# One block for both graph layers of a GNN kernel: weights, counts and features fetched across layer boundaries, feed-forward weights turned inside it, fewer steps in the quantisation chain

## The chip, the cores and the metric

The kernel runs on one core of one Trainium2 chip. The metric is the device time of one execution in microseconds (us); less is better. A core has TensorE (PE in the profile; its weight loads are PEld), VectorE (DVE), ScalarE (ACT), GpSimd (POOL) and SyncE (SP, which here only issues DMAs). The engines run on their own and meet at semaphores; each engine takes its instructions strictly in the order in which they are written.

## The reference, cut to what matters

A chain of four layers over 1250 rows of 1024 values (10 tiles of 128 rows), each adding to x: graph attention, a mixture of eight experts, a two-layer graph network, and a feed-forward layer with fake quantisation. The change touches the last two.

```python
# graph network, twice (relu between); src, dst: 41,250 edges
agg = segment_sum(h[src], dst); mean = agg / max(deg, 1)
h = h @ W_self + mean @ W_neigh + b
# feed-forward: weights quantised in blocks of 32 to 4 bits, activations to 16 bits by their global maximum
def act_qdq(x):
    scale = max(max(abs(x)) / 32767, 1e-12)
    return clip(round(x / scale), -32768, 32767) * scale
x = act_qdq(layernorm(x))
up = act_qdq(x @ lpbq_dequant(w_up).T)
gate = act_qdq(x @ lpbq_dequant(w_gate).T)
sig = clip(round(sigmoid(gate) * 65536), 0, 65535) / 65536
gate = act_qdq(gate * sig)
o = act_qdq(gate * up)
out = o @ lpbq_dequant(w_down).T
```

## The kernel before, in words

Everything is float32. A product of high precision is three PE products of rounded parts: each operand is split into a high part (ACT copies it) and a low part (DVE subtracts), and `products` (L160) multiplies high x high, high x low and low x high. Each 128x1024 result from 1024 inner values so takes 8 x 3 x 2 = 48 matmuls of 512 columns.

The graph layers use (mean of h) @ W_neigh = mean of (h @ W_neigh). Each layer n is two phases, and each phase is a block of its own, in which every engine starts only after the block before is over and all its DMAs have landed:

- `neighbour_phase` n: h @ W_neigh for all ten tiles, kept in SBUF in two parts (`nodes`, "neighbours" in the profile). For n = 0 the tile is first made here: x1 (loaded) plus the gathered expert row, layer norm, turned by PE (8 transposes), split, stored to `nodes_t_dram`. For n = 1 the turned features are loaded, and DVE quantises the nine 128x1024 tiles of feed-forward weights beside the products (L1486 to L1492, seven operations each).
- `aggregate_phase` n: for every tile the counts matrix times all kept neighbour rows (`add_up`, 40 matmuls, L1740), h @ W_self (`own`, 48 matmuls), mean and sum on DVE; layer 0 ends in relu, a turn (L1758) and a store; layer 1 adds x2, measures the norm (`finish`) and stores x3.

Each phase first loads its weight matrix by `Split`: eight 512 KB loads, ACT high part (L146), DVE low part (L151). In an aggregate phase DVE stands first at `dve.wait_ge(s_bias, 16)`.

`feed_forward_phase` loads the quantised weights, turns them tile by tile (L1994, split by L1955 and L1893), then per tile of x: norm and quantise (`norm`, four DVE operations), turn (L2007), split, 48 matmuls of 384 columns (L2017). Then comes a chain in which PE has almost nothing to do: `scale_of` finds a global maximum (DVE, a PE transpose, DVE, a PE broadcast, DVE), `quantised` is three whole-array DVE operations (L1775 to L1777), for gate, up, sig, gate*sig and gate*up. Last, per tile: `quantise_o`, turn (L2033), 18 matmuls (L2044), add x3, store.

The order on each engine is set by `pipeline(eng, T, stages)`: at step s every stage (f, lag) is issued for tile s - lag, in the order of the list; the middle steps are a loop of two tiles, the first and last are written out.

## Time and profile before

| | us |
|---|---|
| median of 3 runs (1799.04 to 1800.76) | 1800.38 |
| the profiled execution | 1792.49 |
| its span, first to last instruction | 1790.7 |

The profile is of one execution, which was 0.4% shorter than the median. Busy time is per engine; the view of stretches gives it between two moments, with the granted TensorE clock (1.00 is 2.4 GHz, 0.50 is 1.2 GHz; the clock is at either level, and a number between is a mean over the stretch), the busy share of the DMA engines and what they moved. The phases touched here run from about 797 us (the end of the experts) to the end.

| stretch (us) | what |
|---|---|
| 796 to 955.2 | `neighbour_phase` 0 |
| 955.2 to 1177.6 | `aggregate_phase` 0 |
| 1177.6 to 1312.7 | `neighbour_phase` 1 |
| 1312.7 to 1538.2 | `aggregate_phase` 1 |
| 1538.2 to 1790.7 | `feed_forward_phase` |

### The profile page before, as it was taken

What the parts mean: (1) busy time and instruction counts of PE and PEld (TensorE: products, weight loads), DVE (VectorE), ACT (ScalarE), POOL (GpSimd) and SP (SyncE); (2) the same over time, 40 slices, a digit from 0 to 9 for tenths busy, and PEclk for the clock granted to TensorE, in tenths of its full rate; (3) what the DMA queues carried; (4) which work ended last, traced back from release to release, by engine and by line L of the source; (5) the groups of instructions that cost most, each with busy time, mean ns of one, the idle gap of its engine ahead of it and who ended that gap; (6) DMA issues with size and microseconds to landing.
All of it is one profiled execution on the core that took longest, in us unless ns stands there. A gap on an engine that the chain in (4) does not pass through costs nothing. (4 is left out here: it accounts for less than half of the span.)

```text
span 1790.7 us, 20174 instructions
## 1 busy us (share of the span) xinstructions
PE 1425.6 (80%) x6444; PEld 1106.8 (62%) x6445; DVE 834.5 (47%) x1111; ACT 493.7 (28%) x911; POOL 114.1 (6%) x130
## 2 busy tenths in 40 slices
PE   5778748988623999974997999959949999679528
PEld 3566637777522444433885888847838888569517
DVE  7777756777520122215542322233645444355575
ACT  3998843444323211112112111120011000122100
POOL 2111111111020000000100000000000000000000
PEclk9988879989655999996998999979979999779759
DMA  5122122422196444747645334345355333410002
GB/s 172 37 59 60 40 59 75 139 100 87 64 287 220 152 169 183 270 165 257 215 184 178 120 123 139 116 188 199 111 198 208 127 134 120 190 57 0 0 0 114
DMA packets 85296, 237.89 MB, mean 133 GB/s; under 512 B 9085, under 2 KB 35729, under 8 KB 77935
## 3 DMA queue, kind: packets, MB, share of 16 engines
q1 hardware_dynamic: 78095, 212.63, 33.9%
q10 hardware_dynamic: 3648, 12.92, 2.1%
q0 software_dynamic: 3488, 11.54, 2.0%
q8 instruction: 32, 0.52, 0.1%
q14 instruction: 33, 0.27, 0.0%
HBM read 161.68 MB, written 75.39 MB: 132 GB/s over the span
## 5 line engine op out<-in xcount | busy, mean ns | idle before, releaser
L168 PE MATMUL neighbour_ps_out<-w_sage,neighbour_feat_t 128*128 128x512 f32 x960 | 227.3, 398 | 19.1 <-DVE w_sage L151 16.1
L168 PE MATMUL aggregate_ps_own<-w_sage,aggregate_feat_t 128*128 128x512 f32 x960 | 221.7, 390 | 0.0
L168 PEld LDWEIGHTS neighbour_ps_out<-w_sage,neighbour_feat_t 128*128 128x128 f32 x960 | 183.8, 193 | 58.9 <-issue 16.5
L1740 PE MATMUL aggregate_ps_sum<-neighbours,aggregate_counts 128*128 128x512 f32 x800 | 189.4, 396 | 35.8 <-DVE aggregate_counts_rest L1683 35.8
L168 PEld LDWEIGHTS aggregate_ps_own<-w_sage,aggregate_feat_t 128*128 128x128 f32 x960 | 179.6, 188 | 36.8
L1740 PEld LDWEIGHTS aggregate_ps_sum<-neighbours,aggregate_counts 128*128 128x128 f32 x800 | 153.3, 192 | 68.9 <-DVE aggregate_counts_rest L1683 36.7
L168 PE MATMUL attend_ps_h<-hidden,attend_weights 128*128 128x512 f32 x600 | 152.5, 416 | 6.3 <-DVE attend_weights L806 6.3
L566 ACT ACTIVATE gh_steps<-gh_iota,gh_step_at 128x128 f16<-128x128 f16 x500 | 148.7, 391 | 13.6 <-issue 13.6
L168 PEld LDWEIGHTS attend_ps_h<-hidden,attend_weights 128*128 128x128 f32 x600 | 119.5, 201 | 35.5 <-DVE attend_weights L806 6.5
L168 PE MATMUL gh_ps_h<-w_gnn,gh_normed_t 128*128 128x512 f32 x480 | 132.8, 431 | 8.1 <-POOL w_gnn L352 2.9
L168 PEld LDWEIGHTS gh_ps_h<-w_gnn,gh_normed_t 128*128 128x128 f32 x480 | 97.6, 210 | 30.2 <-POOL w_gnn L352 4.1
L490 DVE SCALAR_TENSOR_TENSOR gh_row_hot<-gh_row_t,col_id 128x640 f16<-128x640 f32 x100 | 77.4, 836 | 46.8 <-issue 46.8
L1695 DVE TENSOR_TENSOR aggregate_work<-aggregate_work,aggregate_ps_own 128x1024 f32<-128x1024 f32 x20 | 24.4, 1221 | 148.3 <-PE aggregate_ps_own L168 148.3
L1308 PE MATMUL expert_ps_y<-expert_w_t,expert_hidden_t 128*128 x192 | 88.8, 605 | 0.0
L1288 PE MATMUL expert_ps_hidden<-expert_w_t,expert_rows_t 128*128 x192 | 87.5, 609 | 0.0
L1164 DVE TENSOR_TENSOR expert_b_t<-expert_b_raw,expert_b_t 1x512 fp32r<-1x512 f32 x12 | 8.2, 680 | 170.1 <-ACT expert_b_t L1205 170.1
L2017 PE MATMUL ffn_ps_gate_up<-ffn_w_t,ffn_normed_t 128*128 128x384 f32 x480 | 86.5, 338 | 0.0
L2017 PEld LDWEIGHTS ffn_ps_gate_up<-ffn_w_t,ffn_normed_t 128*128 128x128 f32 x480 | 83.9, 190 | 0.0
L646 PE MATMUL gh_ps_win<-gh_steps,gh_row_hot 128*128 128x128 f16 x500 | 39.2, 245 | 43.2 <-DVE gh_row_hot L490 29.8
L1474 DVE TENSOR_TENSOR neighbours<-neighbour_ps_out,neighbours 128x1024 f32 (+1 forms) x20 | 24.5, 1225 | 92.1 <-ACT neighbours L1519 91.7
L646 PEld LDWEIGHTS gh_ps_win<-gh_steps,gh_row_hot 128*128 128x128 f16 x500 | 35.2, 111 | 49.0 <-DVE gh_row_hot L490 32.7
L1690 DVE SCALAR_TENSOR_TENSOR aggregate_work<-aggregate_ps_sum,deg,aggregate_bias_rows 128x1024 f32<-128x1024 f32 x20 | 25.7, 1284 | 84.0 <-PE aggregate_ps_sum L1740 83.9
(304 smaller groups left out, 1682.0 us busy)
## 6 DMA issues: line engine op xcount, KB each, us to landing
expert_w_t<-in_L_ffn_W SPq DMA_DIRECT2D x16, 2048.0 KB, 10.1
aggregate_feat_t<-nodes_t_dram SPq DMA_DIRECT2D x20, 1024.0 KB, 6.3
aggregate_counts_raw<-turned_dram SPq DMA_DIRECT2D x20, 640.0 KB, 4.0
nodes_t_dram<-neighbour_feat_t SPq DMA_DIRECT2D x10, 1024.0 KB, 4.6
nodes_t_dram<-aggregate_out_t SPq DMA_DIRECT2D x10, 1024.0 KB, 8.4
neighbour_feat_t<-nodes_t_dram SPq DMA_DIRECT2D x10, 1024.0 KB, 4.9
aggregate_work<-in_L_gnn_W_self SPq DMA_DIRECT2D x16, 512.0 KB, 5.7
counts_dram<-gh_kept SPq DMA_DIRECT2D x25, 256.0 KB, 2.4
```

The costliest lines, as they stand in the source:

```text
L168: last = pe.matmul(out[:, a:b], left(l, k), right(r, k)[:, a:b], start=start and n == 0, stop=stop and n == 2)
L490: last = dve.scalar_tensor_tensor(row_hot[:, slot, j], row_t[:, ds(los[j] + DEEP * i, DEEP)].unsqueeze(2).broadcast_to(here), float(-P * ( ...
L566: last = act.activation(steps[:, slot, j, c, :], iota16[:], ACT.Sign, bias=step_at[:, ds(los[j] + DEEP * i + c, 1)])
L646: last = pe.matmul(ps_win[:, slot, j * P:(j + 1) * P], row_hot[:, slot, j, c, :], steps[:, slot, j, c, :], start=False, stop=False, skip_g ...
L1164: dve.tensor_tensor(b1_t[:, p, 1, :], b1_raw[:], b1_t[:, p, 0, :].bitcast(F32), ALU.subtract).then_inc(s_b1, 1)
L1288: last = pe.matmul(ps_hidden[:], rows_t[:, p, k, :], w[:, 0, k, :], start=False, stop=(k == K - 1))
L1308: last = pe.matmul(ps_y[:, p, a:a + HALF], hidden_t[:, k, :], w[:, 0, k, a:a + HALF], start=False, stop=(k == KM - 1))
L1474: dve.tensor_tensor(flat(nodes[:, ds(t, 1), 1, :]), ps_out[:, p, :], flat(nodes[:, ds(t, 1), 0, :]).bitcast(F32), ALU.subtract).then_inc(s ...
L1690: dve.scalar_tensor_tensor(work[:, 0, :], ps_sum[:], g.deg[:, ds(t, 1)], bias_rows[:], ALU.mult, ALU.add).then_inc(s_mean, 1)
L1695: dve.tensor_tensor(work[:, 0, :], work[:, 0, :], ps_own[:], ALU.add).then_inc(s_out, 1)
L1740: last_mm = pe.matmul(ps_sum[:, a:a + HALF], left[:, j, :], nodes[:, j, r, a:a + HALF], start=start, stop=stop)
L2017: last = pe.matmul(ps_gate_up[:, p, side, 0:I], normed_t[:, p, l, k, :], weight(r, side, k), start=(k == 0 and n == 0), stop=(k == K - 1 a ...
```

## The change

`neighbour_phase` and `aggregate_phase` go; `sage_phase` does both layers in one block, all written out without loops. Its PE work is four sweeps `multiply(m, t)`, m = 0 to 3 (W_neigh0, W_self0, W_neigh1, W_self1), with `add_up` between as before; `ps_own` has two buffers for all sweeps. Buffers share addresses over time. The expert and attention parts are as before.

- A weight row block k of the next matrix is split as soon as the last tile of the sweep has used block k (`s_w_used`); three buffers (four at first) are loaded ahead.
- Counts and features of a next sweep are issued before the sweep before is over.
- In sweep 0 the turn of tile t+1 stands in the middle of the product of tile t.
- In sweep 2 the nine feed-forward weight tiles are loaded one by one (`source`, two buffers), quantised by the same seven operations, turned by PE inside the products (`turn_w`), split in two halves (`turned_w`) and stored in both parts to `w_turned_dram`.
- `feed_forward_phase` loads the turned, split weights (9 MB in place of 4.5 MB) and turns none.
- Quantisation: the lower clip is left out and the upper too, except for sig, so `norm` has three operations and a whole array two; gate and up share one maximum step; gate and sig are worked in halves; ACT scales and rounds sig; the ACT table for the sigmoid is asked for at the block's start.

```diff
+def sage_phase(nc, g, w_sources, biases, w, nodes, ffn_sources):
+    EARLY, LATE = 4, 3
...
+            def store_turned_w(i):
+                for h in (0, 1):
+                    sp.wait_ge(s_turned_w, 2 * i + h + 1)
+                    col = i * D + h * HALF
+                    sp.dma_start(g.w_turned_dram[:, :, col:col + HALF], turned_w[h][:].bitcast(F32)).then_inc(s_turned_w_out[h], 16)
...
+            load_x1(0)
+            for i in range(EARLY):
+                load_w(i)
+            load_x1(1)
+            for i in range(EARLY, K):
+                load_w(i)
...
+            for t in range(T - 1):
+                if t >= 2:
+                    store_turned_w(t - 2)
+                    load_source(t)
+                load_features(2 * T + t + 2)
...
+        def _(dve):
+            add(0)
+            for i in range(K // 2):
+                w_low(i)
+            feat_low(0)
+            for i in range(K // 2, K):
+                w_low(i)
+            add(1)
...
+            for t in range(1, T - 1):
+                quantise(t - 1)
+                if t >= 2:
+                    turned_w_low(t - 2)
+                keep(1, t)
+            quantise(W - 1)
+            rest(T)
+            for i in range(3 * K, 3 * K + LATE):
+                w_low(i)
+            turned_w_low(W - 2)
...
+            def w_high(i):
+                m, k = divmod(i, K)
+                act.wait_ge(s_w_raw[raw_slot(i)], 16 * raw_nth[i])
+                if m and k < K - 1:
+                    act.wait_ge(s_w_used, (m - 1) * (K - 1) + k + 1)
...
+            def turn(v, rows_in):
+                if v > 2 * T:
+                    pe.wait_ge(s_turned_w, 2 * (v - 2 * T))
...
+            turn_features(0)
+            for t in range(T):
+                multiply(0, t, (lambda: turn_features(t + 1)) if t + 1 < T else None)
+            add_up(0, 0)
+            multiply(1, 0)
+            for t in range(1, T):
+                multiply(1, t)
+                turn_out(t - 1)
+                add_up(0, t)
+            for t in range(T):
+                if t == 0:
+                    multiply(2, t, lambda: turn_out(T - 1))
...
+                else:
+                    multiply(2, t, lambda: turn_w(t - 2))
+            turn_w(W - 1)
+            add_up(1, 0)
...
 def feed_forward_phase(nc, g, out):
...
+            sp.dma_start(x3[:, 0:2, :], g.x3_dram[0:2].rearrange("t p d -> p t d")).then_inc(s_x3_first, 16)
+            third = W // 3 * D
             for c in range(3):
-                here = slice(c * third, (c + 1) * third)
-                sp.dma_start(rows[:, here, :], g.w_rows_dram[:, here, :]).then_inc(s_rows[c], 16)
+                for s in (0, 1):
+                    sp.dma_start(w_t[:, s, c * KI * K:(c + 1) * KI * K, :].rearrange("p b c -> p (b c)").bitcast(F32),
+                                 g.w_turned_dram[:, s, c * third:(c + 1) * third]).then_inc(s_w[c], 16)
+                if c == 1:
+                    sp.dma_start(x3[:, 2:T, :], g.x3_dram[2:T].rearrange("t p d -> p t d")).then_inc(s_x3, 16)
...
-            scale, inv = scale_of(1, largest[:, 0, :])
-            quantised(dve, link, gate, gate, inv, scale, -A_MAX - 1.0, A_MAX)
-            scale, inv = scale_of(2, largest[:, 1, :])
-            quantised(dve, link, up, up, inv, scale, -A_MAX - 1.0, A_MAX)
-            dve.wait_ge(s_sig, 1)
-            quantised(dve, link, sig[:], sig[:], 65536.0, 1.0 / 65536.0, 0.0, S_MAX)
-            link(dve.tensor_tensor(gate, gate, sig[:], ALU.mult))
-            link(dve.tensor_reduce(largest[:, 0, :], gate, AX, ALU.max, apply_absolute_value=True))
+            for h in (0, 1):
+                step(dve.tensor_scalar(half(gate, h), half(gate, h), gate_inv, ROUND, ALU.mult, ALU.add))
+                dve.tensor_scalar(half(gate, h), half(gate, h), ROUND, gate_scale, ALU.subtract, ALU.mult).then_inc(s_gate, 1)
+            step(dve.tensor_scalar(flat(up), flat(up), up_inv, ROUND, ALU.mult, ALU.add))
+            step(dve.tensor_scalar(flat(up), flat(up), ROUND, up_scale, ALU.subtract, ALU.mult))
...
+            for h in (0, 1):
+                dve.wait_ge(s_sig_up, h + 1)
+                step(dve.tensor_scalar(half(sig, h), half(sig, h), ROUND, S_MAX, ALU.subtract, ALU.min))
+                step(dve.scalar_tensor_tensor(half(gate, h), half(sig, h), 1.0 / 65536.0, half(gate, h), ALU.mult, ALU.mult))
```

Three places where the order changes. First PE at the end of the first neighbour sweep. Before, the sweep's last products end a block, and the first sum of counts begins the next one (the rows between are branches and waits):

```order
L168 MATMUL neighbour_ps_out<-w_sage,neighbour_feat_t 128x512 x48
...
L1740 MATMUL aggregate_ps_sum<-neighbours,aggregate_counts 128x512 x38
...
L1740 MATMUL aggregate_ps_sum<-neighbours,aggregate_counts_rest 128x512 x20
...
L1740 MATMUL aggregate_ps_sum<-neighbours,aggregate_counts 128x512 x2
L168 MATMUL aggregate_ps_own<-w_sage,aggregate_feat_t 128x512 x48
```

After, in one block, with the turn of the last tile inside the product of the one before:

```order
L1881 MATMUL sage_ps_turn<-ident,sage_normed 128x128 x8
L169 MATMUL sage_ps_own<-w_sage,sage_feat_t 128x512 x72
L1923 MATMUL sage_ps_sum<-neighbours,sage_counts 128x512 x38
...
L1923 MATMUL sage_ps_sum<-neighbours,sage_counts_rest 128x512 x20
...
L1923 MATMUL sage_ps_sum<-neighbours,sage_counts 128x512 x2
L169 MATMUL sage_ps_own<-w_sage,sage_feat_t 128x512 x96
```

The x72 are the second half of tile 8's product and the whole of tile 9's; the 20 products of `counts_rest` are jumped over unless a count is above 4096.

Second SP in sweep 2 of the change, two rounds of the loop with a down weight, whose rows come in pieces (`sage_source` is the raw weight tile, `sage_turned_w` the two halves of a turned one, `sage_feat_t` the features of a later tile):

```order
L1503 DMA w_turned_dram<-sage_turned_w_13283 256x1x512
L1503 DMA w_turned_dram<-sage_turned_w_13284 256x1x512
L1497 DMA sage_source<-in_L_ffn_w_up 128x1024
L1470 DMA sage_feat_t<-nodes_t_dram 128x2048
...
L1497 DMA sage_source<-in_L_ffn_w_down 128x384 x2
L1497 DMA sage_source<-in_L_ffn_w_down 128x256
```

Before, the three raw weights were three loads ahead of all quantising, and only features followed:

```order
L1403 DMA neighbour_rows<-in_L_ffn_w_gate 128x3x1024
L1403 DMA neighbour_rows<-in_L_ffn_w_up 128x3x1024
L1403 DMA neighbour_rows<-in_L_ffn_w_down 128x8x384
```

So a weight's load now stands behind the stores of a turned one, which wait for DVE. Third DVE at the end of sweep 2 of the change:

```order
L1686 TENSOR_TENSOR sage_source<-sage_source,sage_w_scale 128x1024
L1653 TENSOR_TENSOR sage_counts_rest<-sage_counts_raw,sage_counts 128x1280
L1610 TENSOR_TENSOR w_sage<-sage_w_raw_13269,w_sage 128x1024
L1610 TENSOR_TENSOR w_sage<-sage_w_raw_13270,w_sage 128x1024
L1610 TENSOR_TENSOR w_sage<-sage_w_raw_13268,w_sage 128x1024
L1642 TENSOR_TENSOR sage_turned_w_13283<-sage_ps_turn,sage_turned_w_13283 128x512
L1642 TENSOR_TENSOR sage_turned_w_13284<-sage_ps_turn,sage_turned_w_13284 128x512
```

The last quantising step of the ninth weight is the first row; the last two take the eighth turned weight out of `ps_turn`, and only then may PE turn the ninth.

## Rows read from the trace of the kernel before

**Rows 1.** The page, busy time: us, share of the span, instructions

```profile
PE 1425.6 (80%) x6444; PEld 1106.8 (62%) x6445; DVE 834.5 (47%) x1111; ACT 493.7 (28%) x911; POOL 114.1 (6%) x130
```

**Rows 2.** Stretches: length, busy us (instructions) by engine, PE clock, DMA share, GB/s

```profile
796.00:826.60 30.60, 4.33 (x18) 3.26 (x18) 12.72 (x21) 5.68 (x8) 4.61 (x8) 0.59 0.52 189
826.60:955.20 128.60, 120.95 (x546) 99.44 (x544) 59.31 (x73) 25.11 (x33) 6.90 (x12) 0.95 0.55 196
955.20:967.60 12.40, 0.00 (x1) 0.00 (x1) 2.72 (x2) 2.40 (x3) 0.00 (x0) 0.64 0.71 252
967.60:1177.60 210.00, 210.00 (x952) 174.22 (x952) 56.53 (x45) 37.85 (x35) 0.00 (x0) 0.99 0.42 134
1177.60:1197.70 20.10, 1.55 (x10) 1.17 (x9) 3.82 (x4) 4.19 (x4) 0.00 (x0) 0.57 0.53 208
1197.70:1336.10 138.40, 112.31 (x480) 92.13 (x480) 71.77 (x81) 18.16 (x18) 0.00 (x0) 0.91 0.46 175
1336.10:1538.20 202.10, 202.03 (x880) 166.77 (x880) 94.19 (x118) 21.86 (x26) 0.00 (x0) 0.99 0.40 142
1538.20:1588.10 49.90, 19.91 (x91) 16.97 (x92) 25.56 (x33) 10.54 (x11) 0.00 (x0) 0.58 0.52 211
1588.10:1679.70 91.60, 91.56 (x546) 90.98 (x544) 42.85 (x59) 16.26 (x19) 0.00 (x0) 0.99 0.00 0
1679.70:1739.10 59.40, 5.13 (x18) 3.32 (x19) 50.53 (x45) 5.98 (x4) 0.00 (x0) 0.52 0.00 0
```

**Rows 3.** Timeline, start of neighbour phase 0: start, us, engine, [idle before <-releaser]

```profile
811.03 1.28 DVE L1457 SCALAR_TENSOR_TENSOR neighbour_x<-neighbour_y,route_p,neighbour_x 128x1024 f32<-128x1024 f32 x1 [7.80 <-DMA neighbour_y<-y_dram,neighbour_slot_col]
816.10 1.97 PE L1541 MATMUL neighbour_ps_turn<-ident,neighbour_normed 128*128 128x128 f32 x8 [13.89 <-DVE neighbour_normed L1465]
...
847.07 1.97 PE L1541 MATMUL neighbour_ps_turn<-ident,neighbour_normed 128*128 128x128 f32 x8 [7.41 <-DVE neighbour_normed L1465]
```

**Rows 4.** Timeline of PE, first tiles of aggregate phase 0

```profile
967.60 11.58 PE L1740 MATMUL aggregate_ps_sum<-neighbours,aggregate_counts 128*128 128x512 f32 x40 [12.45 <-DVE aggregate_counts_rest L1683]
979.01 11.04 PE L168 MATMUL aggregate_ps_own<-w_sage,aggregate_feat_t 128*128 128x512 f32 x48
989.89 9.23 PE L1740 MATMUL aggregate_ps_sum<-neighbours,aggregate_counts 128*128 128x512 f32 x40
...
999.75 11.14 PE L168 MATMUL aggregate_ps_own<-w_sage,aggregate_feat_t 128*128 128x512 f32 x48
1010.73 9.23 PE L1740 MATMUL aggregate_ps_sum<-neighbours,aggregate_counts 128*128 128x512 f32 x40
```

**Rows 5.** Timeline, one weight tile's quantising, first and last step; below, a DMA issue

```profile
1304.18 1.21 DVE L1486 TENSOR_REDUCE neighbour_w_scale<-neighbour_rows 128x32 f32<-128x1024 f32 x1
...
1308.74 1.23 DVE L1492 TENSOR_TENSOR neighbour_rows<-neighbour_rows,neighbour_w_scale 128x1024 f32<-128x1024 f32 x1
...
neighbour_x<-x_dram SPq DMA_DIRECT2D x10, 512.0 KB, 5.6
```

**Rows 6.** Feed-forward start: a stretch (as Rows 2) and DVE's first norm step

```profile
1548.00:1574.00 26.00, 16.37 (x75) 13.80 (x75) 10.40 (x11) 8.48 (x9) 0.00 (x0) 0.57 0.95 383
...
1575.91 0.80 DVE L1906 TENSOR_SCALAR ffn_normed<-ffn_x,means,rstds 128x1024 f32<-128x1024 f32 x1
```

**Rows 7.** Timeline of the quantisation chain

```profile
1681.59 0.17 DVE L1878 TENSOR_TENSOR ffn_largest<-ffn_largest,exists 128x10 f32<-128x10 f32 x1
...
1683.74 2.22 DVE L1775 TENSOR_SCALAR ffn_rows<-ffn_rows,ffn_scales 128x3840 f32<-128x3840 f32 x1
...
1690.45 3.41 ACT L1969 ACTIVATE ffn_sig<-ffn_rows 128x3840 f32<-128x3840 f32 x1 [8.64 <-DVE ffn_rows L1777]
...
1705.99 4.16 DVE L1924 TENSOR_TENSOR ffn_rows<-ffn_rows,ffn_sig 128x3840 f32<-128x3840 f32 x1
1710.18 4.15 DVE L1925 TENSOR_REDUCE ffn_largest<-ffn_rows 128x10 f32<-128x3840 f32 x1
...
1733.93 0.42 DVE L1775 TENSOR_SCALAR ffn_normed<-ffn_rows,ffn_scales 128x384 f32<-128x384 f32 x1
```

More of the change, by code:

```diff
@@ L21 @@
 QUAD = 4
+SBUF_TOP = 229344
 ROUND = 12582912.0
@@ L1770, in _ @@
-            pipeline(pe, T, [(add_up, 1), (own, 1)] if last else [(add_up, 1), (turn, 2), (own, 1)])
-def quantised(dve, link, out, value, inv_scale, scale, low, high):
-    link(dve.tensor_scalar(out, value, inv_scale, ROUND, ALU.mult, ALU.add))
-    link(dve.tensor_scalar(out, out, ROUND, high, ALU.subtract, ALU.min))
-    link(dve.tensor_scalar(out, out, low, scale, ALU.max, ALU.mult))
+                term(counts, 1, T - 1, False, True).then_inc(s_summed, 1)
+            turn_features(0)
+            for t in range(T):
+                multiply(0, t, (lambda: turn_features(t + 1)) if t + 1 < T else None)
@@ L2000, in _ @@
[L2000 to L2013 removed]
+            measured = [0]
@@ new lines, in level @@
+            def level(n, count):
+                for c in range(count):
+                    measured[0] += 1
+                    pe.wait_ge(s_widest, 2 * measured[0])
+                    last = pe.transpose(ps_scale[0:1, c * P:(c + 1) * P], widest[:, c:c + 1], g.ident[:])
+                last.then_inc(s_level, 1)
+                pe.wait_ge(s_level, 2 * n + 2)
+                pe.matmul(ps_scale[:, 0:count], g.ones[0:1, :], top[0:1, 0:count], start=True, stop=True).then_inc(s_scaled, 1)
+            level(0, 1)
```

1127 lines of the change are left out of this document (645 added, 482 removed).

## The prediction, made before the change was run

> **What bounds the kernel now.** The page comes first: PE is busy 1425.6 of 1790.7 us, DVE half of that [rows 1]. That says PE leads, not where it waits, so I cut the span into stretches at the ends of the phases that the change touches [rows 2]. The reader is to see two kinds of rows. In the aggregate sweeps PE is busy in all of 210.0 and 202.1 us, at a clock of 0.99 to 1.00 (2.4 GHz): nothing but fewer products can shorten these. Between them lie 30.6 us before the first neighbour product, 12.4 us before the first sum of layer 0, 20.1 us before layer 1, 138.4 us with only 112.3 us of PE work up to the sums of layer 1, 49.9 us before the first gate product, and 59.4 us of the quantisation chain with 5.1 us of PE. These are what the change can win, and any win there is a win of the end, since PE has no other work. The timelines then say what ends each wait and how long one operation takes [rows 3 to 7].
>
> A unit first. From the starts in [rows 4], 48 products take 10.9 us (979.01 to 989.89; 10.98 in the next tile), 40 sums and a turn 9.86, so a product 0.227, a turn 0.8, 40 sums 9.1. After the idle stretch the first 40 sums took 11.4 us (967.60 to 979.01): 2.3 us is the price of a return from 1.2 GHz, which the clock of 0.64 in the gap explains.
>
> **First sweep.** Before, it ends at 955.2. The gathered row lands at 811.0 and DVE needs 5.1 us to PE's turn at 816.1 [rows 3]. In the new order DVE then splits four weights and the features, 5 x 1.25 us by the like operation in [rows 5]: first product at 822.3 in place of 826.6. Half of it, 24 products, takes 5.4 + 2.3, to 830. PE then wants the turn of tile 1, but DVE has put four more weight splits (to 827.3) and the 5.1 us of `add` before it: 832.4. PE turns (2.0 us at the low clock) to 834.4, and ends the tile, again 5.4 + 2.3, at 842. A new wait, but the old one (7.4 us before the turn at 847.07) is gone, since tile 2 is now wanted eight microseconds after tile 1. Nine products and eight turns, 98.1 + 6.4, end at 947: **8 us won**. Ends: 3 if the late weights land 5 us later, 10 if the shorter gather chain (its POOL copy goes; I count nothing) helps.
>
> **Layer 0.** Counts are asked for once tile 9's row is made, some 15 us before the sweep's end, and the tenth kept row is wanted only by the last four of 40 sums. So the 12.4 us gap and the 2.3 us of clock go: **14.7 us**. W_self0 is wanted 9 us later; DVE has its eight splits done by then, since `s_w_used` frees one block each 1.4 us. If the loads (three buffers) lag, the next product waits a few microseconds: range 9 to 15. The sweep itself (210.0) stays, with 88 products' and sums' worth per tile; counts now have one buffer, but load, ACT and DVE need about 9 of 20 us. The gap of **20.1 us** before layer 1 goes too: W_neigh1 is split during the last tile and its sums, by my count 20 us after that tile's start against 21 us when it is wanted. Range 15 to 20.
>
> **Sweep 2.** Before, 138.4 us up to the first sum of layer 1. Now PE has ten products (109.0) and nine turns, of which the last stands behind everything: it gets there 116 us after the start. What is late is DVE. One weight tile goes round a ring: quantise 5.8 us (1304.18 to 1309.97), split the turned tile before last in two halves, 1.4 (as one operation 1.2), issue a store, 0.4, and then SP issues the next load, behind 1 MB of stores. A 512 KB load issued right behind a 1 MB store lands after 5.6 us in the median [rows 5]; here half of the store goes 0.7 us earlier, so 5.2. The ring takes 12.9 us, PE's tile 11.7. From the third weight's start at 38 us the ninth is done at 38 + 6 x 12.9 + 5.8 = 121, and 123 with the down weights in three or four pieces each. Then come `rest` (1.5), three weight splits (3.8) and the two halves (1.4): PE may turn the ninth at 130, after a wait of 14 us, and begins the sum at 132. **6.4 us won** of what looked like 22. Ends: if the load lands in 4 us, the ring follows PE and the wait is 3 us (17 won); at 7.2 us the ring is 14.9 and nothing is left (6 lost). The clock's return, 2.3 us in the first sum, is in the 202.1 us of the sweep before as well. Sweep 3 stays at 202, and the tail (`finish` of the last tile) too, though its last PE work is now a sum.
>
> Here the notes can be weighed against the rows. The 5.6 us above was taken at a DMA share of 0.55 (the first sweep, [rows 2]), much as sweep 2 will have (2.5 MB in 12.9 us). The Trainium skill (DMA: Bandwidth & Descriptors, section on latency and other measured facts) says that HBM access takes 0.2 us on average but 2 us under high load; by that rule the ring could be 1.8 us longer, and 12 us of the gain would go. No row here shows it apart from the 5.6 us.
>
> **Feed-forward start.** Before, 40.6 us from the block's start (1547.5) to the first product, then 91.6: together 132. Now nothing is turned, but 9.4 MB of weights come with 5.2 MB of x3. The old start moved data at 383 GB/s [rows 6]. The first x3 rows and both parts of the gate weights, 4.2 MB, take 11 us (12 with the start), up 20; x3's rest (11.5 MB in all) 31. PE: half a product and the turn of tile 1 to 20, up half to 25, half of product 1 to 29; then the norm of tile 2 waits for x3: 31 + 2.5 (three operations of 0.8) + turn 2.0, and the rest of product 1 to 40.5. Eight tiles at 9.16 less one turn, 72.5: 113. **19 us won**; 24 if the clock is up and x3 earlier, 9 at 300 GB/s (x3 at 39 us, and two more waits). The fourth operation of `norm` that goes is worth nothing: PE's tile of 9.2 us hides it.
>
> **Chain.** Whole-array operations take 2.2 us, multiply and reduce 4.15 each, one maximum step 2.15 (1681.59 to 1683.74), the sigmoid 3.4 [rows 7]. New, from the last product: measure 1.9, one double maximum step 3.0; gate in halves 4 x 1.15 and up 2 x 2.25 to 14.0; ACT's four half steps of 1.75, from 7.3 on, end at 14.4 and are hidden but for nothing; two halves of 1.15 + 2.2 + 2.1 to 25.0; step 27.2; two operations, multiply, reduce 12.9 to 40.1; step 42.2; the first output rows 3.3 (5.2 before, from 1733.93 to 1739.1): 45.5. Against 59.4 **13.9 us won**, range 12 to 15. The down products are as before: PE bounds them.
>
> **Sum.** 8 + 14.7 + 20.1 + 6.4 + 19 + 13.9 = 82.1 us. The profiled execution of 1792.5 becomes 1710.4. The median of the runs shown is 7.9 us above that execution, so I forecast **1718 us**.
>
> **Rivals.**
> - *The ring is slower.* The store goes out in 2 KB pieces and a down weight in 1.5 KB or shorter ones. For it: each microsecond more costs seven. Against: [rows 2] show 0.55 of the DMA engines busy, room for 2.5 MB. A ring of 15 to 17 us gives 1733 to 1747. By the skill's rule above it would be 1730. Chance 0.13.
> - *Straight code runs slower than loops,* as every instruction is new, and each sum still jumps over 20 products. Against: in [rows 4] the first tile is written out and the second is in a loop, and their 48 products take 10.88 and 10.98 us. At 1% of the 604 us of sums and products it gives 1724, at 3% 1736. Chance 0.06. The Trainium skill (Runtime: NRT & Kernel Launch, section on instruction fetch mechanics) says that a taken branch to a page not held makes the engine fetch it, and prefers full unrolling; the rows show no cost of the loops that could come back, so I add no gain.
> - *The feed-forward weights come late*: at 300 GB/s 10 us of the 19 are left away: 1728. Chance 0.05, 383 GB/s stood over 26 us.
> - *Slower than before*: the ring again, if it takes more than 12.9 + 82/7 = 24.6 us, at 27 us 1817. A store of 1 MB would have to take 12 us more than now. Against: 0.52 to 0.71 busy moved 208 to 252 GB/s with all piece sizes of these phases. Chance 0.03.
> - *Nothing happens*: a hidden wait serialises the block (an own_taken or w_used count one tile too late), each sweep would then keep its old gap: 1798. I followed each count and found none: 0.01.
>
> **How the numbers follow.** My forecast holds with 0.72. Its own range is 1705 to 1732; the ring takes the upper end to 1738, the loads that come sooner the lower one to 1703. The measurement tells about 0.2% (3.6 us) from no change. All cases but the last two are faster: 0.96, within 0.2% 0.01, slower 0.03.
>
> **What would show it.** Right: one idle stretch of PE of 2 to 5 us in the first product; no gap above 2 us from there to the end of sweep 1; a wait of 8 to 20 us before the ninth weight turn, put down to DVE's `turned_w`; gate products 12 us after the block's start with one wait for `norm` near 30 us; the chain at 45 to 46 us. Wrong: waits of PE for features or `w_sage` in any sweep but the first tile's, products above 0.23 us at a clock of 1.00, a second wait of more than 5 us inside sweep 2, or a chain above 50 us.

## The result, and the profile after

| | before | after |
|---|---|---|
| median (us) | 1800.57, 4 runs (1799.04 to 1803.30) | 1729.72, 4 runs (1724.96 to 1733.47) |
| ratio of after to before | | 0.9604, 95% interval 0.9577 to 0.9630 |
| the profiled execution | 1792.49 | 1733.47 |

Forecast were 1718 us and a range of 1703 to 1738. The sign was right and the range holds the time, but the sum of 82 us was too large: 71 were won, and by the two traces, from the start of the block `sage` (before: of the block `neighbour`) to the end, only 66.3 (989.1 to 922.8). A later comparison of both kernels gave a ratio of 0.9633 (0.9606 to 0.9659), 66.6 us. The stretches below are compared by the two traces.

The busy line of the page after. It answers to [rows 1]: PE has lost nothing of its work, the time came out of its idle time.

```profile
PE 1422.8 (82%) x6442; PEld 1102.7 (64%) x6443; DVE 814.9 (47%) x1090; ACT 497.7 (29%) x924; POOL 112.0 (6%) x120
```

The view of stretches after, with the columns of [rows 2]: start of the block to its first product; the rest of the first sweep; sums and W_self0; sweep 2; sums and W_self1; the last row to the feed-forward block; that block to its last gate product; the quantisation chain.

```profile
808.60:827.40 18.80, 2.34 (x9) 1.65 (x9) 10.70 (x16) 7.25 (x8) 2.81 (x3) 0.50 0.84 302
827.40:960.90 133.50, 124.21 (x553) 101.97 (x554) 65.78 (x80) 28.66 (x36) 6.55 (x7) 0.95 0.63 223
960.90:1168.40 207.50, 207.50 (x954) 172.61 (x952) 61.52 (x49) 42.34 (x41) 0.00 (x0) 1.00 0.42 153
1168.40:1308.70 140.30, 121.18 (x562) 99.95 (x560) 81.63 (x98) 25.88 (x32) 0.00 (x0) 0.95 0.53 193
1308.70:1510.10 201.40, 201.40 (x882) 166.37 (x880) 91.97 (x117) 20.15 (x25) 0.00 (x0) 0.99 0.45 146
1510.10:1519.80 9.70, 0.15 (x1) 0.00 (x0) 6.61 (x10) 0.29 (x1) 0.00 (x0) 0.70 0.14 54
1519.80:1633.40 113.60, 99.53 (x563) 98.07 (x563) 44.28 (x55) 19.10 (x21) 0.00 (x0) 0.89 0.32 130
1633.40:1679.40 46.00, 5.04 (x19) 2.86 (x17) 39.53 (x41) 9.00 (x7) 0.00 (x0) 0.54 0.00 0
```

The reader is to see that two rows of [rows 2] have no counterpart, the 12.4 us before the sums of layer 0 and the 20.1 us before layer 1, and that PE is busy in all of 207.5 and 201.4 us. But PE is idle for 9 us in the second row and for 19 in the fourth. Set against the terms of the prediction:

| step | before | after | forecast won | won |
|---|---|---|---|---|
| First sweep, from the block's start (801.6, 808.6) | 153.6 | 152.3 | 8 | 1.3 |
| Layer 0: gap, and clock behind it | 12.4 + 210.0 | 207.5 | 14.7 | 14.9 |
| gap before layer 1 | 20.1 | 0 | 20.1 | 20.1 |
| Sweep 2 | 138.4 | 140.3 | 6.4 | -1.9 |
| Sweep 3, `finish` of the last row | 202.1 + 9.3 | 201.4 + 9.7 | 0 | 0.3 |
| Feed-forward start, to the last gate product | 132.2 | 113.6 | 19 | 18.6 |
| Chain | 59.4 | 46.0 | 13.9 | 13.4 |
| down products | 51.6 | 52.0 | 0 | -0.4 |
| sum | | | 82.1 | 66.3 |

Four terms are right within a microsecond. Two are off by 7 and 8 us, and these two are what the experiments are about. First, PE's timeline in the first sweep (start, us, and in brackets the idle time before and what ended it):

```profile
839.23 1.97 PE L1881 MATMUL sage_ps_turn<-ident,sage_normed 128*128 128x128 f32 x8 [4.27 <-DVE sage_normed L1627]
...
881.22 1.09 PE L1881 MATMUL sage_ps_turn<-ident,sage_normed 128*128 128x128 f32 x8 [3.73 <-DVE sage_normed L1627]
```

The wait before the turn of tile 1 (839.23) is the one foretold. That before the turn of tile 4 (881.22) is not. Its `normed` comes from a row that SyncE asked for late. SyncE's issues, and the first VectorE operation on that row:

```profile
865.19 3.24 SPq L1447 DMA_DIRECT2D sage_w_raw<-in_L_gnn_W_self  x3
868.48 0.95 SPq L1452 DMA_DIRECT2D sage_x<-x_dram  x1
```

```profile
876.61 1.28 DVE L1617 SCALAR_TENSOR_TENSOR sage_x<-sage_y,route_p,sage_x 128x1024 f32<-128x1024 f32 x1 [7.69 <-DMA sage_x<-x_dram]
```

The row's load stands behind a 1 MB store and three loads of W_self0, and lands 8 us after its issue; VectorE waited 7.69 us for it.

PE's timeline of sweep 2, the rows with a wait and the first sum:

```profile
1195.30 7.34 PE L169 MATMUL sage_ps_own<-w_sage,sage_feat_t 128*128 128x512 f32 x24 [4.09 <-DMA sage_feat_t<-nodes_t_dram]
...
1269.42 5.75 PE L169 MATMUL sage_ps_own<-w_sage,sage_feat_t 128*128 128x512 f32 x24 [1.58 <-DMA sage_feat_t<-nodes_t_dram]
...
1283.22 5.78 PE L169 MATMUL sage_ps_own<-w_sage,sage_feat_t 128*128 128x512 f32 x24 [1.72 <-DMA sage_feat_t<-nodes_t_dram]
...
1307.07 1.94 PE L1881 MATMUL sage_ps_turn<-ident,sage_source 128*128 128x128 f32 x8 [11.74 <-DVE sage_turned_w L1642]
1308.66 11.19 PE L1923 MATMUL sage_ps_sum<-neighbours,sage_counts 128*128 128x512 f32 x40
```

The wait of 11.74 us stands where it was foretold. The three for features were not foretold; the first is followed by 24 products in 7.3 us, where the later tiles take 5.7: the granted clock is 0.76 over 1195.3 to 1202.4, so it was at 1.2 GHz for part of them, and 1.00 in the tile behind. SyncE's issues ahead of that first wait show why: two weight tiles, three blocks of W_self1 and the counts (3.2 MB) go first, the features after them.

```profile
1181.11 0.81 SPq L1497 DMA_DIRECT2D sage_source<-in_L_ffn_w_gate  x2
1181.97 1.60 SPq L1447 DMA_DIRECT2D sage_w_raw<-in_L_gnn_W_self  x3
1183.61 0.44 SPq L1478 DMA_DIRECT2D sage_counts_raw<-turned_dram  x1
1184.15 7.41 SPq L1470 DMA_DIRECT2D sage_feat_t<-nodes_t_dram  x2
```

The feed-forward start and the chain on PE:

```profile
1532.25 7.01 PE L2235 MATMUL ffn_ps_gate_up<-ffn_w_t,ffn_normed_t 128*128 128x384 f32 x24 [3.02 <-DMA ffn_w_t<-w_turned_dram]
...
1553.03 1.97 PE L2223 MATMUL ffn_ps_turn<-ident,ffn_normed 128*128 128x128 f32 x8 [4.55 <-DVE ffn_normed L2090]
```

```profile
1635.88 0.67 PE L2212 MATMUL ffn_ps_scale<-ident,ffn_widest 128*1 128x128 f32 x2 [2.29 <-DVE ffn_widest L2056]
...
1679.38 2.90 PE L2265 MATMUL ffn_ps_gate_up<-ffn_w_t,ffn_o_t 128*128 128x512 f32 x6 [0.42 <-DVE ffn_o_t L2153]
```

Gate products begin 12.4 us after the block's start (1519.8; forecast 12), there is one wait for the norm, 33 us after it (forecast near 30), and from the last gate product (1633.4) to the first down product it is 46.0 us.

### The profile page after: what moved, and what is told of

Read it like the earlier page. It is cut to its first block and busy times, and to the rows that moved or that the text cites. A ratio compares the mean times of both kernels' runs of the same rounds, so it can differ in the third digit from the quotient of the medians.

```text
span 1731.4 us, 19096 instructions
## 1 busy us (share of the span) xinstructions
PE 1422.8 (82%) x6442; PEld 1102.7 (64%) x6443; DVE 814.9 (47%) x1090; ACT 497.7 (29%) x924; POOL 112.0 (6%) x120
## 5 line engine op out<-in xcount | busy, mean ns | idle before, releaser
L169 PE MATMUL sage_ps_own<-w_sage,sage_feat_t 128*128 128x512 f32 x1920 | 451.3, 395 | 11.1 <-DMA sage_feat_t<-nodes_t_dram 7.4
L169 PEld LDWEIGHTS sage_ps_own<-w_sage,sage_feat_t 128*128 128x128 f32 x1920 | 363.9, 190 | 88.3 <-DMA sage_feat_t<-nodes_t_dram 8.6
L1923 PE MATMUL sage_ps_sum<-neighbours,sage_counts 128*128 128x512 f32 x800 | 187.4, 393 | 0.0
L1923 PEld LDWEIGHTS sage_ps_sum<-neighbours,sage_counts 128*128 128x128 f32 x800 | 150.8, 190 | 31.1
L491 DVE SCALAR_TENSOR_TENSOR gh_row_hot<-gh_row_t,col_id 128x640 f16<-128x640 f32 x100 | 77.4, 836 | 46.8 <-issue 46.8
L2235 PE MATMUL ffn_ps_gate_up<-ffn_w_t,ffn_normed_t 128*128 128x384 f32 x480 | 90.1, 348 | 3.0 <-DMA ffn_w_t<-w_turned_dram 3.0
L1673 DVE SCALAR_TENSOR_TENSOR sage_work<-sage_ps_sum,deg,sage_work 128x1024 f32<-128x1024 f32 x20 | 25.7, 1284 | 116.7 <-PE sage_ps_sum L1923 116.6
L1289 PEld LDWEIGHTS expert_ps_hidden<-expert_w_t,expert_rows_t 128*128 128x128 f32 x192 | 36.3, 194 | 46.2 <-issue 46.2
L1262 PE MATMUL expert_ps_y<-ident,expert_edges_in 128*128 128x128 f32 x100 | 22.3, 400 | 52.7 <-ACT expert_edges_t L1231 49.4
L1309 PEld LDWEIGHTS expert_ps_y<-expert_w_t,expert_hidden_t 128*128 128x128 f32 x192 | 35.1, 193 | 44.2 <-issue 44.2
L1800 ACT ACTIVATE sage_counts<-sage_counts_raw 128x1280 fp32r<-128x1280 f32 x20 | 25.3, 1267 | 122.0 <-PE sage_ps_sum L1923 109.6
```

Source lines behind the costliest of these rows:

```text
L169: last = pe.matmul(out[:, a:b], left(l, k), right(r, k)[:, a:b], start=start and n == 0, stop=stop and n == 2)
L491: last = dve.scalar_tensor_tensor(row_hot[:, slot, j], row_t[:, ds(los[j] + DEEP * i, DEEP)].unsqueeze(2).broadcast_to(here), float(-P * ( ...
L1262: last = pe.transpose(ps_y[:, n % 2, (b - K * n) * P:(b - K * n + 1) * P], edges_in[:, t, j * P:(j + 1) * P], g.ident[:])
L1289: last = pe.matmul(ps_hidden[:], rows_t[:, p, k, :], w[:, 0, k, :], start=False, stop=(k == K - 1))
L1309: last = pe.matmul(ps_y[:, p, a:a + HALF], hidden_t[:, k, :], w[:, 0, k, a:a + HALF], start=False, stop=(k == KM - 1))
L1673: dve.scalar_tensor_tensor(work[:], ps_sum[:], g.deg[:, t:t + 1], work[:], ALU.mult, ALU.add).then_inc(s_sum_taken, 1)
```

## Experiments

The runs were made on several chips, and an interval is some 5 us wide to either side. So a second measure stands beside the medians: the time in the trace from the block's first PE operation to the last down product. It is 917.7 and 919.2 us in two executions of the changed kernel, 983.7 and 984.0 in two of the kernel before.

| kernel | ratio to before | median (us) | block to end (us) | against changed (918.5) |
|---|---|---|---|---|
| changed, again | 0.9633 (0.9606 to 0.9659) | 1731.81 | 919.2 | |
| `tail` | 0.9598 (0.9573 to 0.9623) | 1724.25 | 912.6 | -5.9 |
| `ring` | 0.9555 (0.9529 to 0.9581) | 1715.64 | 904.1 | -14.4 |
| `feat` | 0.9613 (0.9587 to 0.9638) | 1725.10 | 910.8 | -7.7 |
| `first` | 0.9545 (0.9519 to 0.9572) | 1713.84 | 902.0 | -16.5 |
| `first_v` | one run | 1722.51 | 908.8 | -9.7 |
| `clips` | 0.9688 (0.9658 to 0.9717) | 1739.84 | 922.6 | +4.1 |
| `late` | 0.9691 (0.9664 to 0.9718) | 1742.15 | 925.4 | +6.9 |
| `whole` | one run | 1741.82 | 929.4 | +10.9 |
| `best` | 0.9417 (0.9392 to 0.9443) | 1692.23 | 876.8 | -41.7 |

`tail`, `ring`, `feat` and `first` ran on one chip (before: 1795.17), the changed kernel again, `clips`, `late` and `best` on another (before: 1798.42), `first_v` and `whole` once each on a third (before: 1794.67). The medians of `tail` and `feat` can't be told from the changed kernel's; what they show is read from the traces. The block's time also takes in differences that no edit made: in `clips` and `late` the stretches that the edit leaves alone are together some 3 us shorter than in the changed kernel, so that 6.8 and 10 us in the edited stretch come out as 4.1 and 6.9 here. What an edit costs or gives is therefore read in its own stretch.

**The ring: load ahead of store (`ring`).**

```diff
                 if t >= 2:
-                    store_turned_w(t - 2)
                     load_source(t)
+                    store_turned_w(t - 2)
```

> Edit: in sweep 2 SyncE issues the load of the next weight tile ahead of the store of the turned one. Theory (the ring goes through the store: SyncE waits for VectorE's halves, and the load queues behind 1 MB): the distance between two quantise starts falls from 13.8-14.8 us to PE's own tile of 11.7 to 12.5; the last quantise starts 10 us earlier; the wait before the ninth turn falls from 11.7 us to 0-5; kernel 7 to 12 us faster than the changed one. Rival (bandwidth: the bytes are the same whatever their order): distance stays at 13.8-14.8, time as the changed kernel within 2 us. PE's waits for features (4.1, 1.6, 1.7) stay.

In the changed kernel one round of the ring, on VectorE and then on SyncE, is:

```profile
1239.09 1.22 DVE L1680 TENSOR_REDUCE sage_w_scale<-sage_source 128x32 f32<-128x1024 f32 x1 [4.25 <-DMA sage_source<-in_L_ffn_w_up]
...
1243.67 1.23 DVE L1686 TENSOR_TENSOR sage_source<-sage_source,sage_w_scale 128x1024 f32<-128x1024 f32 x1
1244.93 1.29 DVE L1642 TENSOR_TENSOR sage_turned_w<-sage_ps_turn,sage_turned_w 128x512 fp32r<-128x512 f32 x2
...
1253.03 1.22 DVE L1680 TENSOR_REDUCE sage_w_scale<-sage_source 128x32 f32<-128x1024 f32 x1 [5.68 <-DMA sage_source<-in_L_ffn_w_up]
```

```profile
1245.65 1.19 SPq L1503 DMA_DIRECT2D w_turned_dram<-sage_turned_w  x2
1246.88 0.86 SPq L1497 DMA_DIRECT2D sage_source<-in_L_ffn_w_up  x1
```

Quantise 5.84 (1239.09 to 1244.93), the two halves 1.29, the issue of the store up to that of the load 0.66, the load 6.15: 13.94 us. In `ring` two quantise starts are 11.77 us apart, exactly PE's tile, and nothing is waited for between them:

```profile
1265.45 1.21 DVE L1680 TENSOR_REDUCE sage_w_scale<-sage_source 128x32 f32<-128x1024 f32 x1
...
1277.22 1.21 DVE L1680 TENSOR_REDUCE sage_w_scale<-sage_source 128x32 f32<-128x1024 f32 x1
```

What the order does to the load of one weight tile (the DMA issues of sweep 2: count, size, median us from issue to landing), in the changed kernel and in `ring`:

```profile
sage_source<-in_L_ffn_w_up SPq DMA_DIRECT2D x3, 512.0 KB, 6.1
```

```profile
sage_source<-in_L_ffn_w_up SPq DMA_DIRECT2D x3, 512.0 KB, 3.4
```

PE in `ring`, the ninth turn and the first sum:

```profile
1289.30 1.06 PE L1881 MATMUL sage_ps_turn<-ident,sage_source 128*128 128x128 f32 x8 [2.54 <-DVE sage_turned_w L1642]
1290.12 10.05 PE L1923 MATMUL sage_ps_sum<-neighbours,sage_counts 128*128 128x512 f32 x36
```

The wait before the ninth turn falls from 11.74 to 2.54 us, those of 1.6 and 1.7 for features go as well, and sweep 2 takes 126.4 us in place of 140.3. The first feature wait, 4.08 (at 1190.65), stays. The theory on the ring held, and the rival on bandwidth fell: the same bytes, in 126 us at 213 GB/s in place of 193. But more was won than the 7 to 12 us expected, and two of the three waits for features, which I had expected to stay, went with the order.

**The end of sweep 2 (`tail`).**

```diff
-            quantise(W - 1)
-            rest(T)
-            for i in range(3 * K, 3 * K + LATE):
-                w_low(i)
             turned_w_low(W - 2)
+            quantise(W - 1)
+            rest(T)
+            for i in range(3 * K, 3 * K + LATE):
+                w_low(i)
```

(and on SyncE `store_turned_w(W - 2)` ahead of the next three `load_w`)

> Edit: at the end of sweep 2 VectorE splits the turned weight tile before last (turned_w_low(7)) before it quantises the last one, and its store is issued ahead of three weight loads. Theory 1 (the ninth turn waits for the order on VectorE: rest and three weight splits stand between the last quantise and the halves): the turn comes right behind the quantise of tile 8, 6 us earlier, the wait of 11.7 us falls to 5 to 6, the end of the kernel is 6 us earlier (ratio to the changed kernel 0.9965). Theory 2 (the ring of load, quantise and store sets it): the order at its end is worth 1 us or less. Rival: the missing gain of sweep 2 lies elsewhere and the sums then wait for the counts: same time as the changed kernel.

```profile
1298.49 1.97 PE L1881 MATMUL sage_ps_turn<-ident,sage_source 128*128 128x128 f32 x8 [4.96 <-DVE sage_source L1686]
```

The wait falls to 4.96 us and is now put down to the last quantise (L1686) and no longer to the halves; sweep 2 takes 134.8 us, 5.5 less. So of the wait of 11.7 us some 6 were the order on VectorE, and not the ring. The two edits overlap: once the last quantise starts 13 us earlier in the sweep (`ring`), the halves behind `rest` and three splits cost only the 2.54 us above.

**The features behind 3.2 MB (`feat`).**

```diff
+            load_features(2 * T + 2)
             load_source(0)
             load_source(1)
+            load_features(2 * T + 3)
             for i in range(3 * K, 3 * K + LATE):
                 load_w(i)
             load_counts(T)
-            for t in range(T - 1):
+            for t in range(2, T - 1):
```

> Edit: at the start of sweep 2 the features of its tiles 2 and 3 are loaded ahead of the first weight tiles, of three W_self1 blocks and of the counts. Theory: PE's wait of 4.1 us for features, and the 1.7 us of clock behind it, go, but the ninth turn is set by the ring, which does not go through PE; so the wait before it grows from 11.7 to 15-19 us and the kernel wins only 0 to 3 us. Rival (each wait of PE is added to the time): wait before the ninth turn unchanged at 11-12 us, kernel 6 us faster.

```profile
1172.16 22.02 PE L169 MATMUL sage_ps_own<-w_sage,sage_feat_t 128*128 128x512 f32 x96
...
1297.26 1.94 PE L1883 MATMUL sage_ps_turn<-ident,sage_source 128*128 128x128 f32 x8 [10.96 <-DVE sage_turned_w L1644]
```

My theory fell and the rival held. The first wait is gone (96 products in one piece from 1172.16), the wait before the ninth turn has not grown (10.96 us), and sweep 2 takes 132.9 us, 7.4 less. The third weight's quantise starts 38.3 us after the sweep's start, against 43.4 in the changed kernel. The ring does go through PE, once: the load of the third weight tile waits for the first `turn_w`, and that stands in the middle of the tile whose features were late. All later rounds are counted from there.

**The first sweep (`first`, `first_v`).** `first` has both hunks, `first_v` the first alone, on VectorE and likewise on ScalarE with `root(1)` and `w_high`.

```diff
+            add(1)
             for i in range(K // 2, K):
                 w_low(i)
-            add(1)
...
             for t in range(T):
-                if t >= 2:
-                    load_x1(t)
+                if 0 < t < T - 1:
+                    load_x1(t + 1)
                 store_x2(t)
```

> Edit: in the first sweep VectorE and ScalarE do tile 1's add and norm ahead of the last four weight splits, and each row is loaded ahead of the store of the row and of the features before it (so also ahead of the three W_self0 loads). Theory (the 7 us that the sweep ended later than forecast are waits for tile 1's norm, 4.3 us, and for the row that stood behind three weight loads, 3.7 + 1.6 of clock): both waits go, the sweep ends at 143 to 146 us after the block's start in place of 152.3, kernel 6 to 9 us faster than the changed one. Rival (the transfers of 0.5 MB pieces that all want the same queue set it: the wait shows up at another tile): at most 2 us.

> Half of the edit first: VectorE and ScalarE do tile 1's add and norm ahead of the last four weight splits; SyncE's order stays. Theory (the two waits are separate): the wait of 4.3 us for tile 1's norm goes, that of 3.7 us behind the three W_self0 loads stays, and the slow clock with it: first sweep ends at 146 to 148 us after the block's start (152.2 as changed, 138.1 with both halves). Rival (the order on VectorE alone gave the 14 us, the loads follow by themselves): 138 to 140.

The stretch from the first product to the first sum in `first`:

```profile
823.60:942.60 119.00, 119.00 (x553) 99.16 (x554) 65.75 (x81) 29.21 (x36) 6.57 (x7) 0.98 0.69 251
```

PE in `first_v`, the one wait that is left above 1 us:

```profile
872.16 1.97 PE L1881 MATMUL sage_ps_turn<-ident,sage_normed 128*128 128x128 f32 x8 [3.31 <-DVE sage_normed L1627]
```

With both halves PE is busy in all of 119.0 us, and the sweep ends 138.1 us after the block's start: 14 us won, twice what I had expected, since the wait at tile 1 also held the clock down for half a tile and small waits between tiles went too. With the first half alone it ends at 144.4, a little sooner than the 146 to 148 expected; the wait at tile 4 and its slow clock stay. So the order on VectorE gave 8 us and that on SyncE 6. The rival (waits move to other tiles) fell.

**Part of the chain undone (`clips`).**

```diff
-            step(dve.tensor_scalar(flat(up), flat(up), ROUND, up_scale, ALU.subtract, ALU.mult))
+            step(dve.tensor_scalar(flat(up), flat(up), ROUND, A_MAX, ALU.subtract, ALU.min))
+            step(dve.tensor_scalar(flat(up), flat(up), -A_MAX - 1.0, up_scale, ALU.max, ALU.mult))
```

(the same for the halves of gate and for the gated product)

> Part of the chain undone: the third pass of the quantisation (maximum, then scale) put back for gate, up and the gated product; the maximum steps, the sigmoid on ScalarE and its halves stay as changed. Theory (the chain is VectorE's operations in a row, so each pass counts in full): 2 x 1.22 + 2.22 + 2.22 = 6.9 us more, chain from 43.6 to 50.5 us. Rival (the sigmoid's steps on ScalarE are what ends the first part): the pass over up is hidden, 4.6 us or less.

VectorE, the two passes over up in place of one:

```profile
1641.31 2.16 DVE L2124 TENSOR_SCALAR ffn_gate_up<-ffn_gate_up 128x3840 f32<-128x3840 f32 x1
1643.50 2.22 DVE L2125 TENSOR_SCALAR ffn_gate_up<-ffn_gate_up,ffn_scales 128x3840 f32<-128x3840 f32 x1
```

The chain grows by 6.8 us to 52.8 (counted from the first maximum step, from 43.5 to 50.3; the medians differ by 8.0): each pass counts in full, and the rival fell. By this the third passes are half of the 13.4 us that the shorter chain won; the other half, the maximum steps taken together, the sigmoid's scaling on ScalarE and its halves, was not taken apart.

**Counts asked for late (`late`).**

```diff
                 if c == 0:
-                    sp.wait_ge(s_turn, T)
-                    sp.wait_ge(s_added, T)
+                    sp.wait_ge(s_own, T)
```

> Part of the fetching ahead undone: the first counts of layer 0 are loaded only once PE has ended the last product of the first sweep. Theory (the 12.4 us gap before the first sum was the load and split of the counts): the gap comes back with load 4 to 5.5, ScalarE 1.3, VectorE 1.5, so 7 to 9 us, and 2.3 us of clock in the next tile: 9 to 11 us more than the changed kernel. Rival (the gap was the kept row of tile 9 and W_self0 as well, which are also ahead now): less than 4 us, as the counts come under their cover.

```profile
970.87 9.89 PE L1922 MATMUL sage_ps_sum<-neighbours,sage_counts 128*128 128x512 f32 x36 [7.57 <-DVE sage_counts_rest L1652]
981.57 1.20 PE L1922 MATMUL sage_ps_sum<-neighbours,sage_counts 128*128 128x512 f32 x4 [0.81 <-DVE neighbours L1647]
```

A gap of 7.57 us comes back (load 4.7, ScalarE 1.3, VectorE 1.5), and the sweep behind it takes 2.7 us more, with the 0.81 and the slow first sums (36 in 9.9 us) in it: 10 us, and the medians differ by 10.3. Expected were 9 to 11; the rival fell. So the fetching ahead of the counts alone is worth most of the 14.9 us of layer 0.

**Weights split only once the sweep has ended (`whole`).**

```diff
-                if m and k < K - 1:
-                    act.wait_ge(s_w_used, (m - 1) * (K - 1) + k + 1)
-                elif m:
+                if m:
                     act.wait_ge(s_own, m * T)
```

> Part of the fetching ahead undone: ScalarE splits a weight block of the next sweep only once the whole sweep before has ended (one wait for s_own), not block by block behind the last tile's products. Theory (the gaps closed because loads and counts are early; the eight splits, 1.25 us each, fit under the sums of 9 to 11 us that follow): 0 to 3 us more in all, no wait of PE above 2 us at the start of the sweeps of W_self0, W_neigh1 and W_self1. Rival (the freeing block by block is what closes the gap before layer 1): 5 to 10 us more at the start of sweep 2.

```profile
970.25 2.08 PE L1921 MATMUL sage_ps_sum<-neighbours,sage_counts 128*128 128x512 f32 x4 [4.08 <-DVE neighbours L1648]
...
1184.25 1.97 PE L1879 MATMUL sage_ps_turn<-ident,sage_work 128*128 128x128 f32 x8 [6.37 <-ACT sage_work L1802]
```

No product waits for its weights, as I had expected, but the kernel is 11 us slower by the block's time, where 0 to 3 were expected; the rival comes nearer, though not by its mechanism. Both new waits of PE are for something else: the kept row of tile 9, which the last sums need, and the last row of layer 0. ScalarE shows what held them:

```profile
967.71 1.01 ACT L1791 ACTIVATE neighbours<-sage_ps_own 128x1024 fp32r<-128x1024 f32 x1
...
1177.21 1.06 ACT L1769 ACTIVATE w_sage<-sage_w_raw 128x1024 fp32r<-128x1024 f32 x1 [1.54 <-DMA sage_w_raw<-in_L_gnn_W_neigh]
1178.17 1.01 ACT L1808 ACTIVATE sage_out_t<-sage_ps_turn 128x1024 fp32r<-128x1024 f32 x1
```

`keep_high` of the last row (967.71) and the output of tile 8 (1178.17) stand on ScalarE behind splits, the later of which wait for their loads: the eight take 15.5 and 15.7 us, not the 10 that I had counted. They take as long in the changed kernel (16.0), but there they start 7.6 us before the first sum of layer 0 (953.27) and not 0.3 after it (958.11), and the last row is kept 2.6 us after that sum's start and not 9.9; before layer 1 both are some 7 us sooner too. Behind the output VectorE still has the bias, the sum and PE's next row. So the blocks freed one by one are worth 11 us, and not for the weights: the splits start 7 to 8 us sooner, and what stands behind them on ScalarE comes in time.

**The kernel before, once more (`before_again`).**

> The kernel before once more, for how much the part that no edit touches varies. In its first profile the aggregate block began at 801.6 us, in the seven profiles of the changed kernel and its variants at 803.8 to 811.0. Theory (executions differ there by themselves, the attention and expert code is the same): between 801 and 811, and the same distance of 989 us from there to the end. Rival (the changed kernel makes that part slower): 801.6 again within 1 us.

```profile
810.20 0.37 PE L1532 MATMUL neighbour_ps_turn<-ident,neighbour_widest 128*1 128x128 f32 x1 [5.46 <-DVE neighbour_widest L1440]
```

The block starts at 810.20 us, where it started at 801.84 in the first profile, and from there it is 984.0 us as against 983.7. The thirteen profiled executions have that start between 801.8 and 811.1, and no kernel stands apart. The untouched part varies by 9 us by itself; why was not looked into.

**All four edits (`best`).** Beside them the x3 rows of tiles 2 and 3 come in a transfer of their own:

```diff
-                    sp.dma_start(x3[:, 2:T, :], ...).then_inc(s_x3, 16)
+                    sp.dma_start(x3[:, 2:4, :], ...).then_inc(s_x3_next, 16)
+                    sp.dma_start(x3[:, 4:T, :], ...).then_inc(s_x3, 16)
```

> The four edits (tail, ring, feat, first) together, and in the feed-forward block the rows x3 of tiles 2 and 3 as a transfer of their own, ahead of the other six tiles. Theory (each edit takes away a wait of its own and PE bounds the rest): first sweep ends at 138 us after the block's start (152.2), sweep 2 takes 117 to 119 us (140.1), the wait of 4.6 us for the norm of tile 2 in the feed-forward goes: 40 us less than the changed kernel, about 1685 us or a ratio to the kernel before of 0.938. Rival (with PE never waiting the queue is too full: 2.5 MB in 11.7 us is 213 GB/s more evenly, plus the weights): the waits move to other tiles and 10 to 15 of the 40 us are not seen, ratio 0.945.

The stretches of `best`: first sweep from its first product, sweep 2, gate products:

```profile
826.80:945.60 118.80, 118.80 (x552) 98.99 (x553) 65.71 (x81) 29.21 (x36) 6.55 (x7) 0.98 0.70 252
1153.30:1273.90 120.60, 117.91 (x560) 98.02 (x558) 76.84 (x94) 24.14 (x31) 0.00 (x0) 1.00 0.63 224
1497.90:1591.80 93.90, 93.89 (x552) 93.29 (x552) 39.10 (x45) 16.60 (x18) 0.00 (x0) 0.97 0.26 108
```

PE waits 2.7 us in sweep 2 and nowhere else in these rows; the gate products take 93.9 us in place of 101.2. 39.6 us less than the changed kernel on the same chip, as the theory said (40). Sweep 2 took 120.6 (120.8 from its first product), which is above the 117 to 119 expected: the wait before the ninth turn is still 2.27 us. This version beats both kernels: 0.9417 of the kernel before. The 0.938 expected was reckoned from 0.960 for the changed kernel, which measured 0.9633 in this comparison.

## Why the prediction was right, and where it was off

**What held.** The sum's frame: PE bounds everything, so each stretch without PE work that goes is won in full. Layer 0, the gap before layer 1, the feed-forward start and the chain were forecast at 67.7 us and gave 67.0. `late` and `clips` show two of these causes directly: counts late, 10 us back; passes back, 6.8. How the gain of the feed-forward start comes about, and the other half of the chain's, is read from the timelines and was not taken apart by a run. Rival *straight code runs slower* fell: the sweep of layer 0 takes 207.5 us in straight code against 210.0 in loops, and 2.3 of the 2.5 are the clock behind the gap. *Weights come late*, *slower than before* and *nothing happens* fell with the table above. The rival on the ring is the one that came partly true: its round is longer than the 12.9 us of the sum, but short of the 15 to 17 of the rival.

**Step "First sweep", 8 forecast, 1.3 won.** First product at 18.8 us after the block's start (forecast 20.7) and turn of tile 1 at 30.6 (30.8): this half of the step was right. It failed at "nine products and eight turns, 98.1 + 6.4": the sum has PE waiting for nothing there, and the three W_self0 loads ahead of a row on SyncE's queue are not counted in it. From 840.85 to the first sum 9.5 products and eight turns take 120.0 us; the forecast has 112.6 for them, the clock behind the foretold wait included. The 7.4 us between are the waits for tiles 4 and 9 (3.7 + 1.3), the clock behind the first of them (1.6) and 0.8 of small ones. In `first`, where nothing is waited for, the same work takes 110.6. `first_v` and `first` show that both this and the foretold wait were only an order; whether the store or the three loads hold the row's load more was not taken apart. The 1.3 us lie below the term's own ends, 3 to 10.

**Step "Sweep 2", 6.4 forecast, 1.9 lost.** The ring and the order at its end are what set the ninth turn, as forecast. Two things failed: a wait of PE for features, which the sum puts at nothing, delays the ring's start, and the load in the ring was taken too short. These are the third quantise start and the ninth:

```profile
1211.76 1.22 DVE L1680 TENSOR_REDUCE sage_w_scale<-sage_source 128x32 f32<-128x1024 f32 x1 [0.47 <-DMA sage_source<-in_L_ffn_w_gate]
...
1294.99 1.22 DVE L1680 TENSOR_REDUCE sage_w_scale<-sage_source 128x32 f32<-128x1024 f32 x1 [6.02 <-DMA sage_source<-in_L_ffn_w_down]
```

The third comes 43.4 us after the sweep's start, where the prediction has 38: the features of tile 2, which stood behind 3.2 MB, cost 4.1 us of waiting and 1.7 of clock (`feat` gives them back: 38.3). The ring takes 13.9 us in the mean and not 12.9, so the six rounds (the rivals have seven) 83.2 and not 77.4; almost all of this is the load, 6.15 us and not 5.2. From the ninth start to the turn it took 12.1 us, not 14.6. Together 5.4 + 5.8 - 2.5 = 8.7 us late at the turn, 8.3 at the first sum. The Trainium skill (DMA: Bandwidth & Descriptors, section on latency and other measured facts) has HBM at 0.2 us on average and 2 us under high load; by that the ring would have been 14.7 us (an estimate: 12.9 + 1.8). The trace lies between, but `ring` shows that the load's time here goes by what is ahead of it on the queue, and not by how much is moved in all: the same load lands after 3.4 us when no store of its round is ahead of it, at a higher rate over the sweep (213 GB/s against 193). The 5.6 us of [rows 5], from which I had 5.2, already held such a queue.

**The range.** Both misses point the same way and add to 15 us, and the other terms do not make them good. The measured 1729.7 lies 2 us below the upper end of the own range (1732). By the later comparison, where 66.6 us were won, the same base gives 1733.8, inside only by the ring's extra (1738). And nearly half of the miss came from the first sweep, for which that width was not meant. In so far it is luck that the range holds.

**Its signs.** Of the list in the prediction the wait in the first product, the ninth turn, the feed-forward and the chain came as said. "No gap above 2 us from there to the end of sweep 1" did not (3.7 us at tile 4), and of the signs against it "waits of PE for features" came three times.

**The profiled time and the median.** The 7.9 us between the two were carried over to the forecast. By the repeat they belong to the untouched part (801.8 or 810.2 at its end) and say nothing of the change; without them the forecast would have been 1710, further off.

## What to carry to other kernels

When loads and stores share one issuing queue, write down every issue ahead of each load, with its bytes: here all four unforeseen waits above 1.5 us, and most of the 20 us by which sweep 2 could be shorter, were transfers in the wrong order, while the DMA engines were busy for half of the time (0.53 in sweep 2). In a ring of load, work and store, issue the next load ahead of the store, and look for the one place where the ring starts: what is late there is late in all rounds. And ask of each early step what it can hold on an in-order engine: eight splits begun 7 to 8 us later cost nothing in themselves and 11 us to what stood behind them (`whole`).

## What the runs showed of the hardware

- A 512 KB load (of an up weight, three in each run) issued behind two 512 KB stores landed after 6.1 us in the median, one issued ahead of them after 3.4 (`ring`).
- The nine waits of PE for features of 3.5 to 4.2 us were each followed by 24 products in 7.2 to 8.5 us in place of 5.7, with a granted clock of 0.76 in the changed kernel (0.65 in `tail`) and of 1.00 in the tile behind; a wait of 4.1 us so cost 5.7 to 6.9. Ten waits for features of 1.0 to 1.7 us cost nothing more (24 products in 5.74 to 5.78). In between it goes either way: waits of 1.83 (`first_v`), 1.94 (`late`) and 2.13 us (changed, again) were followed by 7.34 to 7.39, waits of 2.17 (`tail`) and 2.29 us (`clips`) by 5.78 and 5.74.
- Straight code of ten written-out tiles ran at the pace of the loop: the sweep of layer 0 took 207.5 us in all nine executions without a gap at it, 210.0 in loops behind a gap, of which 2.3 are the slow first sums.
